# A two-attention, two-FFN block: one PSUM bank moved from the row maxima to the side tasks of the second attention, and its VectorE order changed

### Which function is being tuned?

```python
q = (x @ Wq.T + bq).reshape(b, l, h, hd).transpose(0, 2, 1, 3)   # h=32, hd=16
k = (x @ Wk.T + bk).reshape(b, l, h, hd).transpose(0, 2, 1, 3)
v = (x @ Wv.T + bv).reshape(b, l, h, hd).transpose(0, 2, 1, 3)
scores = jnp.einsum('bhqd,bhkd->bhqk', q, k) / math.sqrt(hd)
scores = jnp.where(causal, scores, -jnp.inf)
att = jax.nn.softmax(scores, axis=-1)
out = jnp.einsum('bhqk,bhkd->bhqd', att, v)
out = out.transpose(0, 2, 1, 3).reshape(b, l, d)
return out @ Wo.T + bo
x = x + attention_b(layernorm(x))
```

### Which lines change?

In attention b alone (`rope` is false) the row maxima get two PSUM banks where they had three, and the side tasks get three where they had two. VectorE takes the reductions of a position, the scaling of F, the first-half stack copies and the token statistics and normalisation ahead of the token splits, output sums and P remainders; before, reductions and token work came last. In the timetable of attention b each T and each F comes one position earlier.

```diff
-    MAXIMA, TASKS = 3, 2
+    MAXIMA, TASKS = (3, 2) if rope else (2, 3)
...
                         if i == ROWS_AT and (after := following(region, b, s, 1)) is not None:
                             max_rows(*after)
+                        if not rope:
+                            maxima_of(region, b, s, i)
                     for _, bb, _, n in table.started(region, pos, 1, "F"):
                         finish(where, b0 + bb, n)
                     for _, u, t, p in table.turned(region, pos, 1):
                         if p == 0:
                             stack_out(dve.tensor_copy, dve, where, u, t, p)
+                    if not rope:
+                        tokens_of(region, pos, b0)
                     for kind, bb, _, t in table.started(region, pos, 1, "X", "C"):
...
-                    if step is not None:
-                        maxima_of(region, b, s, i)
-                    tokens_of(region, pos, b0)
                     if rope:
+                        if step is not None:
+                            maxima_of(region, b, s, i)
+                        tokens_of(region, pos, b0)
                         for _, bb, u, t in table.started(region, pos, 2, "P"):
                             remainder(where, b0 + bb, u, t)
...
 PLAN_B = timed(
     *[(20 * (u - 1) + j, "P", 0, u, t) for u in range(1, 4) for t, j in enumerate((0, 2, 4, 6))],
-    *late(17, 10, "F"), *late(33, 20, "C"),
-    *[(20 * (u - 1) + j, "T", 0, u, t) for u in range(1, 4) for t, j in enumerate((5, 7, 9, 11))],
+    *CONTEXT,
+    *[(20 * (u - 1) + j, "T", 0, u, t) for u in range(1, 4) for t, j in enumerate((4, 6, 8, 10))],
     *[(j, "O", -1, 0, t) for t, j in enumerate((14, 15, 16, 17))],
     *[(j, "X", 1, 0, t) for t, j in enumerate((50, 53, 56, 59))],
     *[(60 + j, "P", 1, 0, t) for t, j in enumerate((0, 2, 4, 6))],
-    *[(60 + j, "T", 1, 0, t) for t, j in enumerate((5, 7, 9, 11))],
+    *[(60 + j, "T", 1, 0, t) for t, j in enumerate((4, 6, 8, 10))],
 )
```

### What does the profiler show before the change?

One profiled execution on the slowest core, in us unless ns is written; L12 is line 12 of the kernel. 1 busy time (PEld: TensorE's weight loads), 2 busy tenths in 40 slices (PEclk: granted clock), 3 DMA queues, 4 the chain that ended last, 5 costly groups with the idle time before them and its releaser, 6 DMA issues. The chain is left out here.

```text
span 1999.9 us, 35941 instructions
## 1 busy us (share of the span) xinstructions
PE 1750.3 (88%) x12624; PEld 1274.2 (64%) x12624; DVE 1198.3 (60%) x2474; ACT 930.2 (47%) x1740; POOL 742.6 (37%) x2278
## 2 busy tenths in 40 slices
PE   4888989989866999997598899899899976999997
PEld 4555656656535777785466676666667644787785
DVE  5777687787637654542566655665655626654543
ACT  3455555465524454541345545554454524544531
POOL 4455454454421221211355445454554521221211
PEclk8999999999997999998699999999999987999999
DMA  3000100100006311010300100101001006311010
GB/s 107 1 1 2 58 8 12 54 2 22 22 32 194 97 53 63 0 43 33 111 1 1 33 28 7 33 2 33 22 1 43 2 32 184 96 64 63 0 42 21
DMA packets 47033, 81.27 MB, mean 41 GB/s; under 512 B 6666, under 2 KB 18570, under 8 KB 46868
## 3 DMA queue, kind: packets, MB, share of 16 engines
q1 hardware_dynamic: 46868, 79.13, 12.5%
HBM read 62.34 MB, written 16.78 MB: 40 GB/s over the span
## 5 line engine op out<-in xcount | busy, mean ns | idle before, releaser
L247 PE MATMUL f_ring<-f_xt,f_codes 128*128 128x512 f32 (+1 forms) x1408 | 361.1, 399 | 6.6 <-DVEq L1395 5.5
L247 PEld LDWEIGHTS f_ring<-f_xt,f_codes 128*128 128x128 f32 (+1 forms) x1408 | 264.2, 188 | 76.2 <-DVEq L1395 6.2
L1253 POOL TENSOR_TENSOR f_ht<-f_work,f_ht 128x512 fp32r<-128x512 f32 (+1 forms) x88 | 114.7, 1307 | 473.5 <-ACT f_ht L1313 473.5
L748 ACT ACTIVATE aa_region<-aa_scores 128x512 f32<-128x512 f32 x320 | 184.8, 598 | 104.8 <-PE aa_scores L997 103.0
L748 ACT ACTIVATE ab_region<-ab_scores 128x512 f32<-128x512 f32 x320 | 184.9, 607 | 84.9 <-PE ab_scores L997 83.1
L1406 DVE TENSOR_TENSOR f_work<-f_ring,f_work 128x512 f32<-128x512 f32 (+1 forms) x176 | 120.6, 689 | 146.4 <-ACT f_work L1302 117.9
L626 POOL TENSOR_SCALAR_AFFINE_SELECT ab_region<-ab_region 128x128 f32<-128x128 f32 x512 | 138.2, 295 | 179.2 <-ACT ab_region L748 178.5
L1302 ACT ACTIVATE f_work<-f_ring,f_scales 128x512 f32<-128x512 f32 (+1 forms) x176 | 120.8, 686 | 171.8 <-PE f_ring L247 171.2
L247 PE MATMUL f_ring<-f_dcodes,f_ht 128*128 128x512 f32 (+1 forms) x704 | 176.0, 405 | 10.2 <-DVE f_down_x L1376 9.3
L626 POOL TENSOR_SCALAR_AFFINE_SELECT aa_region<-aa_region 128x128 f32<-128x128 f32 x512 | 138.4, 299 | 97.6 <-ACT aa_region L748 96.9
L852 DVE TENSOR_REDUCE aa_nmax<-aa_maxima 128x1 f32<-128x384 f32 (+1 forms) x256 | 149.8, 615 | 26.3 <-PE aa_maxima L960 24.9
(11 more groups left out here) (185 smaller groups left out, 3389.7 us busy)
## 6 DMA issues: line engine op xcount, KB each, us to landing
f_x<-mid SPq DMA_DIRECT2D x32, 256.0 KB, 4.1
f_raw<-mid SPq DMA_DIRECT2D x32, 256.0 KB, 4.1
f_raw<-in_gate_q SPq DMA_DIRECT2D x10, 512.0 KB, 7.3
f_raw<-in_up_q SPq DMA_DIRECT2D x10, 512.0 KB, 4.2
f_raw<-in_down_q SPq DMA_DIRECT2D x10, 512.0 KB, 3.7
aa_x<-in_x SPq DMA_DIRECT2D x16, 256.0 KB, 3.5
aa_res<-in_x SPq DMA_DIRECT2D x16, 256.0 KB, 3.0
mid<-aa_res SPq DMA_DIRECT2D x16, 256.0 KB, 2.0
```

The costliest lines, as they stand in the source:

```text
L247: mm = pe.matmul(out, w, x, start=start and i == 0, stop=stop and i == len(pairs) - 1)
L748: act.activation(probs[:, s // 2 % 2, SUB * (s % 2) + i, :], scores[:, sbk, :], ACT.Exp, scale=0.25).then_inc(scores_freed[sbk].sem, 1)
L1253: pool.tensor_tensor(ht[0:r, LO, n, :], hid[0:r, n % 2, :], ht[0:r, HI, n, :].bitcast(F32), ALU.subtract).then_inc(hid_lo.sem, 1)
```

### What were the times without the change?

| | before |
|---|---|
| time, median of 3 runs | 2003.81 us (2001.85 to 2004.83) |
| the profiled execution | 2001.85 us, span 1999.9 us |
| TensorE busy | 1750.3 us (88%) |
| VectorE busy | 1198.3 us (60%) |
| ScalarE busy | 930.2 us (47%) |
| GpSimd busy | 742.6 us (37%) |
| attention b, 1060 to 1460 us: TensorE / VectorE / ScalarE / GpSimd busy | 362.95 / 249.00 / 200.42 / 199.86 us |
| granted TensorE clock in that stretch | 0.99 |

### Did it help?

Slower: a run takes 3.3% more time than it did.

The changed kernel takes 2066.77 us (median, 2063.78 to 2073.09) against 2002.83 us for the kernel before on the same chip: a ratio of 1.0326, 95% interval 1.0295 to 1.0358. The profiled execution has a span of 2068.0 us against 1999.9 us.

The account below looks back on a forecast made before the run. TensorE was taken to set the pace in attention b. Terms +5 (stack transpose's bank), +12 (GpSimd's copies), +8 (maxima), -7 (token split), -8 (elsewhere) gave +10, less overlap about +7 us: 2011 us, range 1988 to 2027.

Parts of the forecast that it names:

- GpSimd's copies: Attention b: the last P's later split and earlier transposes, just after GpSimd's copies, add 8 to 16 us over 16 units.
- The wrong bank: Attention b: the stack transpose waits for F's bank in all 16 units, about 24 us against 19 before, +5.
- Maxima: Attention b: with two banks TensorE runs one reduction less ahead, in four or five stretches per batch, about +8 us.
- The 8 us to come back elsewhere: Attention b: reductions no longer queue behind late remainders, some 8 us gained.
- waits for the token split: Attention b: TensorE's 5.9 us of waits for a bank freed by a token split go, scaled to 7 us gained.
- wait of the context transpose: Attention b: its 9.5 us of waits for a bank freed by a P remainder go, as it takes a long-free bank.

### Why it came out 3.3% slower, and where the prediction failed

**The main cause** is the new VectorE order together with the earlier timetable. VectorE runs its instructions in the order of its program, and the change put the reduction of a position ahead of the work that frees task banks. The scores for that reduction come behind a projection of some 2.5 us on TensorE. VectorE idled for them (290 us over attention b in waits for scores, 35 us before), with tasks behind the wait that TensorE and ScalarE had finished; one P remainder ran 2.6 us after it was ready. The earlier timetable put F, P and T at one position just there, so that the next stack transpose wanted the bank of the projection while reduction, scaling, stack copy and remainder still had to run: 29.0 us in 13 waits of mostly 2.2 and 3.4 us, against 1.8 us before. The waits for a bank of maxima rose by as much, from 6.4 to 33.7 us; what fell in return was the context transpose's wait for a remainder (14.8 to 2.3 us), the wait for the scaling (8.0 to 3.8 us) and that for the token split (5.9 us to nothing). With the old VectorE order put back alone the kernel took 2012.0 us (1.0030 of the kernel before), with the old timetable put back alone 2020.0 us (1.0075), with both parts in place 2066.8 us (1.0326); each ratio is to the kernel before in the same series of runs, whose median was 2007.2 us in the first two and 2002.8 us in the last. Either part without the other costs under 1% once there are three task banks; the two together cost what was measured. The order is not harmless in itself: alone, on the old banks and timetable, it took 2047.2 us (1.0214), with F waiting 18.7 us for the bank of a remainder. The third bank gives the slack that the order needs, and the earlier timetable takes it away again. Of the timetable both halves count: with F alone put back to its old place the kernel still took 2049.4 us (1.0219).

**The second half of the cost is mostly the clock.** The span grew by 68.1 us: 30.8 us of it idle time of TensorE, 37.3 us more busy time for the same matmuls, at a lower granted clock (0.939 against 0.954 over the whole span). TensorE was busy for 103 us at half clock before and for 167 us after; half of the difference, 32 us, is my estimate of the clock's part. The rest is near what the two banks of maxima brought without any loss of clock: with the old VectorE order, at 0.953, TensorE's busy time is 8.2 us above the kernel before, most of it because the matmuls of the maxima, each as long as before (309 ns), overlap less and cover 144.3 us instead of 137.8. In the changed kernel, behind a stack transpose's wait of 2.19 us that ended at 1066.12 us, the granted clock was 0.50 from about 1066.6 to 1070 us with TensorE busy; the kernel before did it too, behind a 1.96 us wait that ended at 1103.13 us. Its stretches of 1 us from 1104 us (stretch, length, busy of TensorE, its weight loads, VectorE, ScalarE, GpSimd, granted clock, DMA share, GB/s):

```profile
1104.00:1105.00 1.00, 1.00 (x11) 0.61 (x10) 0.47 (x1) 0.60 (x1) 0.23 (x1) 0.62 0.14 49
1105.00:1106.00 1.00, 1.00 (x11) 0.97 (x10) 0.79 (x2) 0.00 (x0) 0.30 (x2) 0.50 0.00 0
1106.00:1107.00 1.00, 1.00 (x7) 0.69 (x5) 0.94 (x3) 0.94 (x2) 0.00 (x0) 0.50 0.00 0
```

In attention b behind 1010 us, waits of 1.45 us or more came 11 times before (19.3 us) and 25 times after (50.6 us), and half clock began during or within 2 us of 19 of these 25. With F alone put back to its old place the idle time stayed the same (282.2 against 280.4 us) with 5 such waits, the granted clock from 1060 to 1600 us was 0.99 instead of 0.94, and TensorE's busy time fell by 21.8 us. But number and sum of such waits do not set the price: with the P remainders moved to the head of VectorE's work of a position there were 32 of them, 51.0 us in sum, half clock began during or within 2 us of only 6, the granted clock was 0.99 and the busy time 1764.1 us. The Trainium skill, "TensorE: Matmul & The Clock Gate", Part 1, says that the granted ratio is either half or full. The stretches here, 0.50 or 1.00 with a mixture only where it changes, agree.

**The direction was right, the size wrong by a factor of nine** (about +7 us forecast, +64 measured). That the sum had the right sign owes something to luck: its largest cost, GpSimd's copies, hardly came, and others, priced low or at nothing, took its place. The steps that failed:

1. *The clock was not in the sum at all.* The prediction priced waits as idle time only. That leaves out the 37 us of busy time, more than half, of which some 32 are the clock's. The trace of the kernel before had the hint: behind a 1.96 us wait for a token split its clock stood at half for three microseconds (0.50 in the stretches from 1105 to 1107 us).
2. *The wrong bank.* The prediction let the second half of T wait for the bank of F, about 1.5 us, once in every unit. Counting the tasks in the order in which banks are given out (P before F in the timetable's list, though TensorE runs F first), it takes the last P's bank in three units of four. P's remainder stands last on VectorE, behind the reduction, the scaling and a stack copy and once per batch behind 1.2 us of token statistics, so the waits were 2.2 to 3.4 us. The prediction had seen that this remainder comes later, but priced it as a wait for GpSimd's copies and not for the bank. In the fourth unit it is F's bank, and there the wait was 1.27 us, near the 1.5 predicted. The net price of this step, forecast as +5 us of idle time, was +12: the waits that it stood for went from 14.8 + 8.0 us to 29.0 + 3.8 + 2.3 us, and stretches at half clock followed them.
3. *Maxima.* Two banks for three was priced at +8 us. With the banks changed alone the maxima waits went from 6.4 to 44.7 us, +38; in the changed kernel they are 33.7 us, +27. The prediction counted one reduction more per stretch short of work; in fact F's scaling, at its new place, stands ahead of the reduction that the last scores of a step wait for, and thirteen such waits between 1040 and 1680 us lasted 1.49 or 2.09 us. With F alone put back none was above 1.2 us.
4. *The 8 us to come back elsewhere,* from reductions that no longer queue behind late remainders, came about as priced, but in the maxima waits of the step above and not as a gain of time. With new banks and the old timetable the new order lowered them from 44.7 to 33.0 us, with the new timetable from 38.4 to 33.7 us. Steps 3 and 4 together were forecast at nothing and came to +27 us. Other waits grew meanwhile: VectorE's own waits changed sides, from ScalarE's copies (164.5 us before) to TensorE's scores (290 us).
5. *GpSimd's copies* were to add 8 to 16 us. They added 3.1 us in the changed kernel, probably since the T waits ahead of them gave GpSimd time; with the old VectorE order they showed, as 10.1 us in 12 waits.

What held: the 5.9 us of waits for the token split went, and so did most of the wait of the context transpose (14.8 to 2.3 us over the attention). All times of the sum were also scaled to an attention of 480 us, four batches of 120; it lasts about 690 us, and a batch 162.

**What stays open.** The runs do not say which wait brings the clock down: a wait of 1.49 us that ended at 1041.93 us in the changed kernel was followed by half clock, while one of 1.49 us that ended at 1048.58 us in the kernel with the P remainders at the head was not. Waits of 2.1 us or more, 11 in the changed kernel, three with F alone put back and none with the remainders at the head, go better with the granted clocks (0.94, 0.99 and 0.99), but no run changes their length alone. T alone put back, and the new timetable on two task banks, weren't tried either.

### What carries over to other kernels?

An engine that serves two queues in order should meet first the work whose input is already there: before moving a reader forward, ask what its producer does just before it, and what will wait behind the head of the line. Moving a consumer earlier in a timetable and moving its server later in another engine's order each use up slack; here, with a third bank in place, each alone cost under 1% and both together 3.3%, so try such parts in pairs, not only singly. And leave room for the clock in a sum of waits, as a range: about 31 us of new idle time came with 37 us of new busy time here, and 36 us of it with 14 in the kernel with the remainders at the head.

### What did the runs show that was not expected?

Nearly the same idle time goes with quite different busy times for the same matmuls: 280.4 us with 1787.6 us, 282.2 us with 1765.8 us, and 285.4 us with 1764.1 us. The second has few waits of 1.45 us or more and the third has the most of all, so shorter pieces are not the whole of it. Two banks of maxima for three cost 38 us of new maxima waits and yet only 0.8% of time, since the third task bank took other waits away.
